# A four-layer graph network on one core: the running maxima stay on the chip, and three weight tables lose their spare columns

### Which function is being tuned?

```python
edge_index = jnp.stack([src, dst])
h = jnp.maximum(_layernorm(x, axis=-1), 0.0)
x = x + _L0_gnn_ref(h, src, dst, edge_weight, ...)   # 3 x (h @ W, weighted segment sum, PReLU, batch norm)
h = jnp.maximum(_layernorm(x, axis=-1), 0.0)
x = x + _L1_gnn_ref(h, edge_index, edge_weight, ...)
h = jnp.maximum(_layernorm(x, axis=-1), 0.0)
x = x + _L2_gnn_ref(h, src, dst)
h = jnp.maximum(_layernorm(x, axis=-1), 0.0)
x = x + _L3_gnn_ref(src, dst, h, edge_attr_3, ...)

def _L3_gnn_ref(source, target, features, hood_coords, Wd1, bd1, g1, b1, Wd2, bd2, g2, b2, W1, W2, W3):
    d = gelu(layer_norm(hood_coords @ Wd1 + bd1, g1, b1))
    d = gelu(layer_norm(d @ Wd2 + bd2, g2, b2))
    logits = (features @ W1)[target] - (features @ W2)[source] + d
    seg_max = jax.ops.segment_max(logits, target, num_segments=m)
    e = jnp.exp(logits - seg_max[target])
    denom = jax.ops.segment_sum(e, target, num_segments=m)
    a = e / denom[target]
    return jax.ops.segment_sum(a * ((features @ W3)[source] + d), target, num_segments=m)
```

### What was edited?

- The maxima are no longer stored in HBM. In each group TensorE transposes them (`turn_maxima`, four transposes of 128x128, half way through the logits of a later group), ScalarE copies the second half's rows to SBUF (`maxima_back`), and every second `collect` begins with a product of 64 weight columns by one moving column that adds the wanted row into one PSUM column (`star`). The column's count ahead of the pass and the read at the end go away.
- The tables of the stages 0, 1, 2, 6 and 10 are multiplied without spare columns: 64 moving columns in place of 128 (in stage 10, of the two products for each block, the second).
- In the stages 1 and 2 the batch-normed features that the residual needs are written by ScalarE, ahead of the copy that feeds TensorE, in place of VectorE; GpSimd's clearing no longer waits for VectorE.

```diff
--- before.py
+++ after.py
@@ -172,7 +172,6 @@
         mask_d = dram("mask_d", [2, HALF])
-        m_d = dram("m_d", [P, HALF])
         x_d = dram("x_d", [NP, D])
...
@@ -265,6 +262,7 @@
         os_rows = [x.rearrange("p (j s w) -> p j s w", j=4, s=2) for x in (sflat[:, 0:GROUP * P], part(GROUP * P))]
+        m_rows = [sflat[:, 1024 + 256 * x:1280 + 256 * x].rearrange("p (j w) -> p j w", j=4) for x in range(2)]
         assert at[0] <= NP, at[0]
...
@@ -302,7 +300,7 @@
         prod = [flat[:, 1024 * h:1024 * h + SC] for h in range(2)]
-        prod_w1 = [psum[:, 4 + h, :] for h in range(2)]
+        prod_w1 = [psum[:, 4 + h, 0:SB * 64] for h in range(2)]
         back = flat[:, 2048:2048 + SC]
...
@@ -312,8 +310,8 @@
         value = psum[:, 2, :]
-        o_back, s_back = psum[:, 3, :], psum[:, 4, :]
-        star_count = psum[0:1, 7, 0:1]
+        o_back, s_back, m_back = psum[:, 3, :], psum[:, 4, :], psum[:, 3, :]
+        star = psum[0:D, 7, 0:1]
         def dense(x, w):
...
@@ -622,13 +614,6 @@
-
-            at = nc.values_load_multi_w_load_instructions(
-                star_at[0:1, 0:1], engines=[mybir.EngineType.SP], min_val=0, max_val=HALF - 1,
-                skip_runtime_bounds_check_because="an edge of the second half")[1][0]
-            for h in range(2):
-                sp.wait_ge(m_stored[h], 16 * TURNS)
-            sp.dma_start(star[:], m_d[D:P, bass.ds(at, 1)], allow_slow_non_contiguous=True).then_inc(star_loaded, 16)
...
@@ -663,8 +648,6 @@
                     pool.wait_ge(z_ready, f * STEPS + i + 1)
-                    if STAGES[f][1] == "affine":
-                        pool.wait_ge(h_kept, (f - 1) * STEPS + i + 1)
                     pool.memset(agg[0:width, i * SC:(i + 1) * SC], 0.0).then_inc(zero_done, 1)
...
@@ -768,6 +751,9 @@
                 elif source == "affine":
+                    if f < 3:
+                        act.activation(h_in[:, bass.ds(i * SC, SC)], cols, ACT.Identity, bias=bn[:, 5:6],
+                                       scale=bn[:, 4:5])
                     act.activation(z, cols, ACT.Identity, bias=bn[:, 5:6], scale=bn[:, 4:5]).then_inc(z_ready, 1)
...
@@ -929,8 +915,13 @@
                     act.wait_ge(summed, PASS0(7) + (c - 1) * GROUP)
-                act.copy(os_rows[x][:, :, :, 0:64], o_back.rearrange("p (j s w) -> p j s w", j=4, s=2))
-                act.copy(os_rows[x][:, :, :, 64:128], s_back.rearrange("p (j s w) -> p j s w", j=4, s=2))\
+                act.copy(os_rows[x][:, :, :, 0:64], o_back.rearrange("p (j s w) -> p j s w", j=4, s=2))\
+                    .then_inc(o_copied, 1)
+                act.copy(os_rows[x][:, :, :, 64:128], s_back.rearrange("p (j s w) -> p j s w", j=4, s=2))
+
+            def maxima_back(c, x):
+                act.wait_ge(m_turned, c + 1)
+                act.copy(m_rows[x], m_back.rearrange("p (j s w) -> p j s w", j=4, s=2)[:, :, 1, :])\
                     .then_inc(rows_ready, 1)
...
@@ -945,8 +936,10 @@
                     act.activation(pp, pp, ACT.Exp).then_inc(p_ready, 1)
-                    act.dma_start(m_d[:, bass.ds(c * GCOLS, GCOLS)], mm[:, h, 1:GCOLS + 1]).then_inc(m_stored[h], 16)
+                    if not at_start(c):
+                        maxima_back(c - 1, 1 - h)
             sums_back(GROUPS - 1, 1)
+            maxima_back(GROUPS - 1, 1)
...
@@ -1143,11 +1136,6 @@
                             relu_steps(f, i + ahead, (h + ahead) % 2)
-                        if source == "affine" and f < 3:
-                            if at_start(i):
-                                dve.wait_ge(bn_done, f)
-                            dve.tensor_scalar(h_in[:, bass.ds(i * SC, SC)], agg[0:wi, bass.ds(i * SC, SC)], bn[:, 4:5],
-                                              bn[:, 5:6], ALU.mult, ALU.add).then_inc(h_kept, 1)
                         finish(f, i, h)
...
@@ -1444,11 +1429,10 @@
             own.wait()
-            count = small[:, 6:7]
-            link(dve.tensor_scalar(star_sel, dst_i[:].rearrange("p (c s) -> p c s", s=2)[:, :, 1], border, None,
-                                   ALU.is_equal))
-            link(dve.tensor_reduce(count, star_sel, AX.X, ALU.add))
-            dve.memset(small[:, 7:8], 1.0).then_inc(star_counted, 1)
+            own.step(dve.tensor_scalar(star_sel, dst_i[:].rearrange("p (c s) -> p c s", s=2)[:, :, 1], border, None,
+                                       ALU.is_equal))
+            own.wait()
+            link(dve.tensor_tensor(star_sel, star_sel, weight[:].rearrange("p (c s) -> p c s", s=2)[:, :, 1], ALU.mult))
             link(dve.scalar_tensor_tensor(pd, dst_i[:], iota_p[:], dst_l[:], ALU.add, ALU.subtract))
...
@@ -1457,8 +1441,6 @@
             dve.wait_ge(star_ready, 1)
-            dve.wait_ge(star_counted, 2)
-            dve.tensor_scalar(star_at[:], star_count, -1.0, None, ALU.add).then_inc(star_known, 1)
...
@@ -1496,7 +1478,7 @@
-                    dve.wait_ge(m_stored[h], 16 * t)
+                    dve.wait_ge(m_turned, c - 1)
                 dve.wait_ge(in3[h], 16 * IN3 * (t + 1))
...
@@ -1551,13 +1533,13 @@
-            dve.wait_ge(star_loaded, 16)
+            dve.wait_ge(fix_pe, 1)
             m_a, f_a, f_b = fix[0:D, 0:1], fix[0:D, 2:3], fix[0:D, 3:4]
...
             link(dve.scalar_tensor_tensor(m_a, mm[0:D, 1, GCOLS:GCOLS + 1], cut, hold, ALU.mult, ALU.add))
-            link(dve.tensor_copy(fix[0:D, 1:2], star[:]))
+            link(dve.tensor_copy(fix[0:D, 1:2], star))
             link(dve.tensor_tensor(fix[0:D, 6:7], m_a, fix[0:D, 1:2], ALU.max))
...
@@ -1580,12 +1562,11 @@
         def _(pe):
-            WEIGHTS = {**{n: l0_w[:, n:n + 2, :].rearrange("p l o -> p (l o)") for n in range(3)}, 4: l1_w1[:], 5: l1_w2[:], 6: l1_w3[:],
+            WEIGHTS = {0: l0_w[:, 0, :], 1: l0_w[:, 1, :], 2: l0_w[:, 2, :], 4: l1_w1[:], 5: l1_w2[:], 6: l1_w3[:],
                        10: l3_w[:, 0:128]}
...
             pe.wait_ge(consts, 4)
-            pe.wait_ge(spare_cleared, 3)
             pe.wait_ge(dve_setup, 1)
...
@@ -1621,9 +1602,9 @@
                         continue
-                    last = pe.matmul(prod[h][:, b * wo:b * wo + w.shape[1]], z, w, start=True, stop=True)
+                    last = pe.matmul(prod[h][:, b * wo:(b + 1) * wo], z, w, start=True, stop=True)
                     if how == "attention":
-                        last = pe.matmul(prod_w1[h][:, b * 64:b * 64 + 128], z, l3_w[:, 128:256], start=True, stop=True)
+                        last = pe.matmul(prod_w1[h][:, b * 64:(b + 1) * 64], z, l3_w[:, 128:192], start=True, stop=True)
                 last.then_inc(z_used, 1)
...
@@ -1835,8 +1816,7 @@
             pe.wait_ge(star_ready, 1)
-            pe.wait_ge(star_counted, 1)
-            pe.matmul(star_count, small[:, 6:7], small[:, 7:8], start=True, stop=True).then_inc(star_counted, 1)
+            pe.matmul(star, zeros_b[:, 0:64], zeros_b[:, 0:1], start=True, stop=False)
...
@@ -1844,13 +1824,15 @@
                     pe.wait_ge(rows_ready, c + 1)
+                if s == 1:
+                    pe.matmul(star, m_rows[x][:, j, :], star_sel[:, bass.ds(c * 4 + j, 1)], start=False, stop=False)
                 if k % 4 == 0:
...
-            def logits(c, t, h, between):
+            def logits(c, t, h, between, halfway=None):
...
@@ -1866,6 +1848,8 @@
                             between()
+                if halfway:
+                    halfway()
                 for s in range(2):
...
@@ -1892,6 +1876,14 @@
+            def turn_maxima(c, h):
+
+                pe.wait_ge(o_copied, c + 1)
+                settle(pe)
+                for j in range(4):
+                    last = pe.transpose(m_back[:, j * P:(j + 1) * P], mm[:, h, 1 + j * P:1 + (j + 1) * P], ident[:])
+                last.then_inc(m_turned, 1)
+
             def values(c, h, between):
...
@@ -1923,14 +1915,20 @@
                     if not (isinstance(c, int) and c == GROUPS - 1):
-                        logits(c + 1, t + h, 1 - h, between)
+                        logits(c + 1, t + h, 1 - h, between,
+                               None if at_start(c) else lambda: turn_maxima(c - 1, 1 - h))
+                    else:
+                        turn_maxima(c - 1, 1 - h)
                     while not at_start(t) and collected[0] < GROUP:
...
             turn_back(GROUPS - 1, 1, lambda: None)
+            turn_maxima(GROUPS - 1, 1)
             for k in range(GROUP):
                 collect(GROUPS - 1, 1, k)
+            pe.matmul(star, zeros_b[:, 0:64], zeros_b[:, 0:1], start=False, stop=True).then_inc(fix_pe, 1)
+
             pe.wait_ge(fix_dve, 2)
```

More of the change, by code:

```diff
@@ L196, in build @@
         iota_p = sb("iota_p", [P, 1])
-        l0_w = sb("l0_w", [D, 4, D])
+        l0_w = sb("l0_w", [D, 3, D])
         l0_b = sb("l0_b", [D, 3])
@@ L203, in build @@
         l1_w2 = sb("l1_w2", [P, 128])
-        l1_w3 = sb("l1_w3", [P, 128])
+        l1_w3 = sb("l1_w3", [P, 64])
         l1_b = sb("l1_b", [P, 320])
-        l3_w = sb("l3_w", [D, 256])
```

(19 more changed lines are left out.)

### What does the profiler show before the change?

One profiled execution on the slowest core, in us unless ns is written; L12 is line 12 of the kernel. 1 busy time (PEld: TensorE's weight loads), 2 busy tenths in 40 slices (PEclk: granted clock), 3 DMA queues, 4 the chain that ended last, 5 costly groups with the idle time before them and its releaser, 6 DMA issues.

```text
span 15759.9 us, 275683 instructions
## 1 busy us (share of the span) xinstructions
PE 11727.4 (74%) x52330; PEld 6543.7 (42%) x52330; DVE 10496.6 (67%) x32760; ACT 2910.3 (18%) x4013; POOL 11209.9 (71%) x11204
## 2 busy tenths in 40 slices
PE   5654444457776777688888887776666666999998
PEld 3333333233333333444454453333222224667666
DVE  6655555556666666777767766666555555999998
ACT  0000000010001000333333323332222222222222
POOL 5777777767775777477767776776677774777775
PEclk9999999998886887799989988887555555999998
DMA  7911111136654665577767766665111112677775
GB/s 291 371 18 15 15 15 15 15 91 196 197 182 130 198 192 171 165 239 232 220 204 238 229 205 189 195 194 143 37 33 33 33 33 72 189 189 188 188 188 149
DMA packets 1538337, 2324.15 MB, mean 147 GB/s; under 512 B 732059, under 2 KB 936219, under 8 KB 1518972
## 3 DMA queue, kind: packets, MB, share of 16 engines
q1 hardware_dynamic: 1065824, 1740.76, 34.2%
q0 software_dynamic: 417280, 476.00, 14.9%
q10 hardware_dynamic: 54300, 97.38, 1.7%
HBM read 1926.62 MB, written 386.37 MB: 147 GB/s over the span
## 4 chain that ended last, share of the span: by engine, by line
PE 45%; DVE 16%; issue 13%; DMA 13%; POOL 7%; DVEq 4%; ACT 1%; SPq 1%; POOLq 1%; ACTq 0%
PE psum L1681 11%; PE psum L1664 10%; DMA a_d<-wide 9%; POOL ring L672 7%; DVE wide L1252 7%; PE psum L1850 4%; PE psum L1747 3%; PE psum L1750 3%; DMA ring<-table,idx 3%; PE psum L1874 3%; PE psum L1865 3%; DVE agg L1175 2%; DVE ring L1161 2%; DVEq L1178 2%; PE psum L1904 1%
## 5 line engine op out<-in xcount | busy, mean ns | idle before, releaser
L672 POOL DMA_INDIRECT ring<-table,idx x10592 | 10278.0, 970 | 3859.2 <-issue 2924.5
L1664 PE MATMUL psum<-ring 128*64 128x128 f32 (+1 forms) x17856 | 4365.1, 353 | 3160.7 <-issue 1099.0
L1175 DVE TENSOR_TENSOR agg<-psum,agg 64x128 f32 (+1 forms) x10592 | 3001.7, 283 | 3577.0 <-PE psum L1664 3386.5
L1664 PEld LDWEIGHTS psum<-ring 128*64 128x64 f32 (+1 forms) x17856 | 2485.2, 183 | 5530.0 <-issue 3633.0
L1681 PE MATMUL psum<-xn_flat,stage 128*64 128x512 f32 (+3 forms) x8820 | 3174.8, 645 | 9.2 <-DMA xn_flat<-a_d 6.0
L1161 DVE TENSOR_SCALAR ring<-iota,dst_l,weight 128x128 f32<-128x128 f32 x7264 | 2533.5, 350 | 737.0 <-issue 497.2
L1681 PEld LDWEIGHTS psum<-xn_flat,stage 128*64 128x64 f32 (+1 forms) x8820 | 1181.3, 183 | 974.0 <-issue 879.5
L1252 DVE RECIPROCAL wide<-wide 128x512 f32<-128x512 f32 x416 | 1390.0, 3341 | 0.8
L746 ACT COPY idx<-src_i 128x16 int32 (+1 forms) x558 | 112.8, 202 | 6574.2 <-PE psum L1664 6480.5
L1754 PE MATMUL psum<-hist_hi,stage 128*128 128x98 bf16 x3344 | 803.8, 246 | 365.2 <-DVE hist_hi L1303 344.5
L697 POOL DMA_INDIRECT a_d<-wide x544 | 880.0, 1618 | 173.3 <-issue 167.2
(11 more groups left out here) (245 smaller groups left out, 11014.6 us busy)
## 6 DMA issues: line engine op xcount, KB each, us to landing
xn_flat<-a_d SPq DMA_DIRECT2D x1960, 512.0 KB
a_d<-wide SPq DMA_DIRECT2D x9, 25088.0 KB, 175.7
ring<-table,idx POOLq DMA_INDIRECT x10592
wide<-in_dst_rows SPq DMA_DIRECT2D x208, 512.0 KB
stage<-table SPq DMA_DIRECT2D x490, 128.0 KB
wide<-w_table SPq DMA_DIRECT2D x1664, 32.0 KB
wide<-edge_d SPq DMA_DIRECT2D x208, 256.0 KB
wide<-mask_d SPq DMA_DIRECT2D x416, 128.0 KB
```

Of the source, the lines that this page charges most:

```text
L672: pool.indirect_dma_start(gathered[:, k, 0:PASS_WIDTH[q]], None, table, bass.IndirectOffsetOnAxis(ap=idx[:, x, k:k + 1], axis=0))\
L1175: dve.tensor_tensor(to, (window3[k % 2] if q == 7 else window[k % 4])[0:w], to, ALU.add).then_inc(added, 1)
L1664: pe.matmul(window[k % 4][0:w], gathered[:, k, 0:w], onehot[:, k % ONEHOTS, :], start=True, stop=True)\
```

### How long did it take before?

| | |
|---|---|
| median of 3 executions | 15780.06 us (15761.79 to 15790.86) |
| profiled execution, its time | 15761.79 us |
| its span | 15759.9 us |
| PE busy (TensorE matmul) | 11727.4 us, 74% |
| DVE busy (VectorE) | 10496.6 us, 67% |
| ACT busy (ScalarE) | 2910.3 us, 18% |
| POOL busy (GpSimd) | 11209.9 us, 71% |

### Faster or slower?

The kernel now needs 1.3% more time.

The kernel after takes 15986.48 us (median; 15968.91 to 15996.79) against 15775.4 us for the kernel before, a ratio of 1.0134 with a 95% interval of 1.0118 to 1.0149. The profiled execution's span went from 15759.9 to 15961.4 us, 201.5 us longer.

A forecast was written before the change was run, and what follows sets the result against it. The prediction took TensorE's products to be the attention pass's whole chain of waits: 1.05 us more in each of 208 groups. It summed 15780 + 218 - 15 = 15983 us and predicted 15980 us, range 15850 to 16100 us.

The forecast's parts named there:

- TensorE is the whole chain of the pass, so what it gets is paid in full: Attention pass, 208 groups of 11.09 us: only TensorE products on the chain, so added TensorE work counts fully unless filling gaps.
- the transposes cost 0.45 us a group: Attention pass: four added transposes a group keep the weight loader 0.42 us, so about 0.45 us.
- the products cost 0.9 us a group, of which 0.3 us hides: Attention pass: four added one-column products a group cost 0.9 us; 0.3 us hides in 0.17 us waits before the collecting product.
- the store that goes away is worth nothing: Attention pass: ScalarE issues the removed store and nobody on the chain waits for it, so no saving was counted.
- the narrower tables save 15 us in all: Stages 0, 1, 2, 6 and 10: halved moving columns save 15 us together, as weight loads stay.
- The other way that the forecast named: Whole kernel: one-column products slip wholly into gaps, transposes overlap neighbours, table products halve, some 15740 us; faster 6%.

### Why was the prediction right in its main step and wrong in a side step?

The kernel became 1.34% slower (15775.4 to 15986.48 us), and the forecast of 15980 us came close, in part by luck: errors of opposite sign cancelled.

**Main cause.** In the attention pass the chain of waits is almost wholly TensorE's: its products follow one another, and in the kernel before only a load now and then comes between. The change gives TensorE four transposes and four one-column products more in each of 208 groups, in exchange for a store to HBM that nobody waited for. A steady group went from 11.09 to 12.05 us, and the pass, from the first to the last scan of the maximum, from 2306.6 to 2490.8 us. With both additions taken out, and no store either, the pass took 2305.7 us. With the transposes and ScalarE's copy alone it took 2390.5 us, some 5 us of them one late gather. So the transposes with their copy cost 84.8 us of pass and the products 100.3 us; by the whole times of these kernels (15796.36, 15877.89 and 15986.48 us) it is 81.5 and 108.6 us.

**Step: TensorE is the whole chain of the pass, so what it gets is paid in full.** Nearly right. With the pass of before put back into the kernel after, its scans again span 2305.9 us. But the kernel before averages 11.14 us a group, not the 11.09 us of the stretch that was read, as at times the chain leads there through a load of the mask (4.2% of it from 13900 to 15600 us), which stretches two groups from 22.18 to 22.76 us in the place looked at. The longer groups, 12.03 us on average, have no load on the chain of the same stretch. So of 0.96 us added to a steady group the pass pays 0.89 us, and 207 intervals grow by 184.2 us in place of 199 us.

**Step: the transposes cost 0.45 us a group.** Right: 0.44 us on the chain, and, with the one-column products left out, 11.53 us a steady group against 11.09 us.

**Step: the products cost 0.9 us a group, of which 0.3 us hides.** The net was near, 0.6 forecast against 0.52 measured, but not in that way. A product of one moving column was taken to be hardly cheaper than one of 128, and it is much cheaper: three of four take 0.06 us on the chain and the first 0.21 us, 0.39 us in all. Next to nothing hid in front of the collecting product, where the forecast saw gaps of 0.17 us. On the contrary, the collecting product behind the first one takes 0.42 us in place of 0.22, 0.2 us more. We read this as the loss of its overlap with the transposes ahead of it; the runs show only that it is back at 0.22 us when the one-column products are left out. Leaving them out shortened the kernel by 109 us and a steady group by 0.52 us. The pass was forecast at +218 us and came to +184.2 us.

**Step: the store that goes away is worth nothing.** Right within the pass: without store, transposes and products it took 2305.7 us, with the store 2306.6 us. What was missed lies ahead of it: the pass's loads waited until the column to be read back was counted. Without the count they start earlier, and from the last table product to the first scan the kernel after takes 28.3 us in place of 39.9, so 11.6 us come back. With count and store put back the gap was 40.2 us. These are gaps of profiles; no difference of whole times shows them.

**Step: the narrower tables save 15 us in all.** Wrong in sign. In stage 6 what TensorE loads ahead of a product (its weights, here the features of 128 nodes) is 128 rows by 128 columns, and the table's matrix is what moves through. There 128 moving columns brought the granted clock from 0.50 (1.2 GHz) to 1.00 (2.4 GHz) in the first steps. With 64 columns it stayed at 0.50, and the stage went from 35.8 to 58.2 us. That one edit made alone in the kernel before cost 21.5 us of the whole (ratio 1.0014, 1.0005 to 1.0023). Undone alone in the kernel after, it gave back the stage: 35.6 us. In stage 1 the table products took 42.2 us before and 42.1 us after: 196 records of 0.215 us with either width. Stage 0 gained 1.3 us, stage 2 0.2 us and stage 10 1.4 us.

Why the width did nothing in stage 1 is read from the loads: the weight loader was busy for 41.9 us of the same stretch with either width, and its loads of 128 columns are unchanged. No run here changed the loads, so this stays a reading. (The profile's 1.00 for the clock in stage 1 is no measurement: in both kernels its clock records begin only past 3410 us, behind that stage. In stage 2, with 0.50 recorded, the same products keep the same pace.) The Trainium skill, TensorE: Matmul & The Clock Gate, section "LDWEIGHTS (loading the stationary operand)", says that a load's time goes with the columns of the stationary operand and not with its rows. The trace agrees: at a granted clock of 0.50 a load of 128 columns took 330 ns in the median with 64 rows (stage 2) and 333 ns with 128 rows (stage 6 of the kernel after).

For the clock, the Trainium skill, TensorE: Matmul & The Clock Gate, section "What's actually happening", says that the default state is throttled and that activity releases the throttle. Stage 6 of the kernel before agrees: it begins at 0.50 and reaches 1.00 after its products have started. Stage 6 of the kernel after adds a warning: 50.00 us of 50 were marked busy at 0.50. The busy share was full and did not show how much was streamed, so it did not tell which clock was granted.

The sum came out near because +184 was forecast as +218 and +21 (stages 6 and 10) as -15; the 11.6 us gained ahead of the pass were not in it. The other way that the forecast named, 15740 us with products hidden, transposes overlapped and tables halved, failed at all three: products and transposes lengthened a steady group by 0.52 and 0.44 us, and the tables did not halve.

Two things stay open. The other 5.3 us ahead of the attention pass, between profiles of one execution each, are no more than the same code moves from one profile to the next. They are +12.8 us ahead of stage 6 and -7.5 us between the stages 6 and 10. The kernel before with only stage 6 made narrow, whose code ahead of that stage is unchanged, also reaches it 13.8 us later (9466.4 us against 9452.6 us). Between the stages 6 and 10 the kernel after and the one with stage 6 wide again, alike there, differ by 14.3 us (3718.0 and 3732.3 us). What moves was not found. ScalarE's taking over the copy of the batch-normed features was not run alone; with either engine the products of stage 1 stay within 0.1 us.

### What carries over to other kernels?

Before work is moved from a DMA queue to an engine, look who waits for the DMA: a store that was off the chain cost nothing here, while 0.06 us of an instruction on the chain's own engine is paid in every group, and an instruction put behind a row of transposes can make the product behind it longer as well. Read the chain over the whole pass, too, and not in one stretch: a load that is late in some groups takes up part of what is added. Columns that look spare can be what lets TensorE's clock rise: read the granted clock of the stage before taking them out. And where the products keep their spacing whatever the moving columns (0.215 us in stage 1 with 128 and with 64), fewer moving columns save nothing.

### What did the runs show of the hardware?

- Products of 128x128 weights in float32 with 128 moving columns brought the granted clock to 1.00 and took 35.6 to 35.8 us for a stage; with 64 columns they ran at 0.50 and took 58.2 to 58.3 us. Half the streaming took 1.63 times as long, in five kernels with the narrow form (58.2 to 58.3 us each) against two with the wide one.
- In stage 2, products with 64 rows of weights stayed at 0.50 with both widths, 41.8 us (128 columns) and 41.6 us (64) from the first to the last, back to back. There the wider form brought no higher clock.
- The same loads of 128x128 in stage 6 took 333 ns in the median at 0.50 and 192 ns in the wide form, most of it at 1.00.
- A product of 64 weight columns by one moving column costs 0.06 us on the chain where it runs on between others, and 0.21 us behind transposes.
